# One-column Gelu, Silu and Exp calls around ScalarE's activations in a transformer tower

### What is the reference?

```python
def token_layer(h):                         # four times, 12 heads, width 192
    q, k, v = heads(h @ Wq + bq), heads(h @ Wk + bk), heads(h @ Wv + bv)
    a = softmax(band_mask(q @ k.T / sqrt(dh))) @ v
    h = layer_norm(h + a @ Wo + bo)
    f = gelu(h @ W1 + b1)                   # the change acts here
    return layer_norm(h + f @ W2 + b2)
def last_layer(x):
    q, k, v = rope(x @ W_attn + b_attn)
    y = softmax(causal(q @ k.T)) @ v @ W_proj + b_proj
    scores = sigmoid(x2 @ gate.T)           # x2: the rows after y
    shared = (silu(x2 @ Ws_g.T) * (x2 @ Ws_u.T)) @ Ws_d.T   # and here
    # then the top rows of each expert, its silu(gate) * up, down, scatter-add
```

### Which lines change?

Two small tiles are added, `zero` (one column of zeros, set once by VectorE) and `spare` (two columns for each s), with a semaphore `tb` that counts two per turn. A one-column Gelu (in the causal layer a one-column Silu, behind the gate's Exp) is put in front of the wait for the feed-forward weights and the up-projections, and a one-column Exp behind the Gelus (in the causal layer behind the copy sT), in front of the copy nT.

```diff
@@ -422,6 +422,8 @@
         ve = sbs("ve", [P, T], F32)
         rstd = sbs("rstd", [P, T], F32)
         shift = sbs("shift", [P, T], F32)
+        zero = sb("zero", [P, 1], F32)
+        spare = sbs("spare", [P, 2], F32)
         gw = sb("gw", [P, 2, E], F32)
         xr = sbs("xr", [P, T, XROW], F32)
         sig = sbs("sig", [P, T, E], F32)
@@ -437,9 +439,9 @@
         ctx.callback(sem.close)
         layer_sems = Semaphores(nc)
         tok = Phase(layer_sems, dict(
-            common, am_in=16, ms=1, ml=MASK_LINKS, hb2=1, w1_ps=FC, g=FC, w2_ps=1, r2=1, var2=1, rstd2=1, h2=1,
+            common, tb=2, am_in=16, ms=1, ml=MASK_LINKS, hb2=1, w1_ps=FC, g=FC, w2_ps=1, r2=1, var2=1, rstd2=1, h2=1,
             h_st=16, sl=TOK_STACK_LINKS, fl=MAX_LINKS, bl=TOK_BACK_LINKS, b2=FFN_LINKS), "t",
-            ("h1", "h1T", "r2", "h_st", "xp"))
+            ("h1", "h1T", "r2", "h_st", "xp", "tb"))
         flat_tok = lambda x: x[:].rearrange("p t d -> p (t d)")
         flat_pT = lambda s: pT[s][:].rearrange("p a b -> p (a b)")
 
@@ -778,6 +780,10 @@
                                                 bias=shift[s][:, t:t + 1], scale=rstd[s][:, t:t + 1])
             ph.inc(last, "h1", s)
 
+        def table(ph, B, k, func):
+
+            ph.inc(nc.scalar.activation(spare[B.s][:, k:k + 1], zero[:], func), "tb", B.s)
+
         def scalar_token(ph, act, G, V, F, K, B):
             if K:
                 act_probabilities(ph, act, K)
@@ -791,11 +797,14 @@
                 act_att(ph, act, K)
             if B:
                 s = B.s
+                ph.wait(act, "tb", s, B.it, 0)
+                table(ph, B, 0, ACT.Gelu)
                 act.wait_ge(w_ffn, B.wf)
                 for f in range(FC):
                     ph.wait(act, "w1_ps", s, B.it, f + 1)
                     ph.inc(nc.scalar.activation(flat_pT(s)[:, f * S:(f + 1) * S],
                                                 up_bank(s, f), ACT.Gelu, bias=b1[:, f:f + 1]), "g", s)
+                table(ph, B, 1, ACT.Exp)
             if K:
                 act_h1(ph, act, K)
 
@@ -814,6 +823,8 @@
                 ph.wait(act, "lg_ps", s, B.it)
                 ph.inc(nc.scalar.activation(sig[s][:], bank[1 - s][3][:, 0:T * E].rearrange("p (t e) -> p t e", e=E),
                                             ACT.Exp, scale=-1.0), "ex", s)
+                ph.wait(act, "tb", s, B.it, 0)
+                table(ph, B, 0, ACT.Silu)
                 for f in range(FSC):
                     ph.wait(act, "sh_ps", s, B.it, 2 * f + 1)
                     ph.inc(nc.scalar.activation(flat_pT(s)[:, f * S:(f + 1) * S], up_bank(s, 2 * f), ACT.Silu), "sg", s)
@@ -1256,6 +1268,7 @@
             for s in ST:
                 nc.vector.memset(hTa[s][DC:DC + 1], 1.0)
                 nc.vector.memset(hT[s][DC:DC + 1], 1.0)
+            nc.vector.memset(zero[:], 0.0)
             nc.vector.memset(rstd[0][:], 1.0).then_inc(c_ok, 1)
             dve.wait_ge(c_ok, 9)
 
@@ -1427,10 +1440,10 @@
 
         layer_sems.close()
         car = Phase(sem, dict(
-            common, x0=1, var0=1, rstd0=1, lg_ps=1, ex=1, sig=1, sh_ps=FC, sg=3, sh=3, sT_ps=1, sT=1,
+            common, tb=2, x0=1, var0=1, rstd0=1, lg_ps=1, ex=1, sig=1, sh_ps=FC, sg=3, sh=3, sT_ps=1, sT=1,
             dn_ps=1, y=1, x_st=16, s_st=16, y_st=16, nl=2, nm=1, sl=CAUSAL_STACK_LINKS, fl=MAX_LINKS, bl=CAUSAL_BACK_LINKS,
             b2=SCORE_LINKS), "c",
-            ("h1", "h1T", "y", "sT", "s_st", "x_st", "y_st", "xp"))
+            ("h1", "h1T", "y", "sT", "s_st", "x_st", "y_st", "xp", "tb"))
         y_out = out.rearrange("b s d -> (b s) d")
         with nc.Block() as block:
             @block.sync
```

### What did one profiled run look like?

How to read it: one execution, slowest core, us unless ns; L and a number is a source line. 1 busy time by engine, 2 the same in 40 slices (tenths; PEclk the granted TensorE clock), 3 DMA queues, 4 the chain that set the end, 5 groups by cost and what they waited for, 6 DMA issues and landing times. The chain is left out here.

```text
span 5774.9 us, 118846 instructions
## 1 busy us (share of the span) xinstructions
PE 5122.6 (89%) x41810; PEld 4016.0 (70%) x41810; DVE 3506.6 (61%) x8938; ACT 2515.8 (44%) x4800; POOL 1118.9 (19%) x1056
## 2 busy tenths in 40 slices
PE   0799999999999999999999999699999822899999
PEld 0577777777777777777777777566666622677777
DVE  6566666666666666666666666477777668122222
ACT  0355555555555555555555555355555500111111
POOL 5111111111111111111111111000000002333443
PEclk9999999999999999999999999899999956899999
DMA  6444444444444444444444444244444300233332
GB/s 102 101 97 87 86 98 90 101 87 96 87 87 99 103 85 93 93 84 95 108 86 88 96 86 91 67 93 90 90 92 88 75 12 0 79 81 83 85 83 41
DMA packets 1283993, 488.96 MB, mean 85 GB/s; under 512 B 1086531, under 2 KB 1270560, under 8 KB 1283872
## 3 DMA queue, kind: packets, MB, share of 16 engines
q1 hardware_dynamic: 1256224, 450.68, 35.9%
q0 software_dynamic: 27648, 36.72, 4.1%
HBM read 162.87 MB, written 60.28 MB: 39 GB/s over the span
## 5 line engine op out<-in xcount | busy, mean ns | idle before, releaser
L752 ACT ACTIVATE pT<-banks 128x384 f32<-128x384 f32 x1920 | 923.2, 490 | 656.9 <-PE banks L522 656.2
L960 DVE TENSOR_REDUCE mx<-banks 128x4 f32<-128x768 f32 x768 | 719.5, 950 | 301.1 <-PE banks L504 301.0
L1143 POOL TENSOR_TENSOR rstd<-ve,half 128x2 f32<-128x2 f32 x288 | 218.4, 758 | 3154.6 <-DVE ve L869 3154.6
L502 PE MATMUL banks<-maskb,eyeb 128*128 128x384 bf16 x1920 | 634.5, 330 | 53.4 <-DMA qkT<-stack 25.6
L504 PE MATMUL banks<-qkT 128*128 128x192 bf16 (+2 forms) x3840 | 634.9, 247 | 0.0
L522 PE MATMUL banks<-qkT 128*128 128x192 bf16 (+2 forms) x3840 | 633.8, 247 | 0.0
L620 PE MATMUL banks<-w,pT 128*128 128x192 f32 x3072 | 552.7, 330 | 72.9 <-ACT pT L797 72.9
L620 PEld LDWEIGHTS banks<-w,pT 128*128 128x128 f32 x3072 | 492.8, 190 | 118.0 <-issue 95.3
L520 PE MATMUL banks<-mseq,eyeb 128*128 128x384 bf16 x1536 | 503.0, 327 | 14.4 <-DMA qkT<-mrT 7.2
L1902 PE MATMUL ps_g<-exp_xT,exp_wg 64*128 64x512 f32 x1152 | 478.0, 596 | 1.0 <-ACT exp_xT L1816 1.0
L606 PE MATMUL banks<-nT,w 128*128 128x256 f32 x1920 | 472.4, 382 | 5.3 <-DMA b<-in_b 2.0
(11 more groups left out here) (202 smaller groups left out, 9018.6 us busy)
## 6 DMA issues: line engine op xcount, KB each, us to landing
hcur<-hbuf SPq DMA_DIRECT2D x164, 192.0 KB, 2.6
resid<-hbuf SPq DMA_DIRECT2D x160, 192.0 KB, 2.5
amb<-am_d SPq DMA_DIRECT2D x130, 192.0 KB, 3.1
hbuf<-hout SPq DMA_DIRECT2D x128, 192.0 KB, 2.0
exp_wg<-in_ewg SPq DMA_DIRECT2D x16, 768.0 KB
exp_wu<-in_ewu SPq DMA_DIRECT2D x16, 768.0 KB
exp_wd<-in_ewd SPq DMA_DIRECT2D x16, 576.0 KB
xs<-xr SPq DMA_DIRECT2D x32, 272.0 KB, 2.2
```

The source lines that it names most:

```text
L502: nc.tensor.matmul(dst[:, 0:SCOLS], eyeb[:], maskb[:, masks, :], start=True, stop=False)
L752: ph.inc(nc.scalar.activation(pT[s][:, h % NPT, :], bank[s][h % 2][:, 0:SCOLS], ACT.Exp, scale=SCALE), "p", s)
L960: last = nc.vector.tensor_reduce(mx[s][:, :, at].rearrange("p t h -> p h t"), src[:, :, 0:SCOLS].rearrange("p h (t k) -> p h t k", t=T), A ...
```

### How fast was the old version?

| | before |
|---|---|
| median of 3 runs | 5772.89 us (5765.99 to 5774.48) |
| profiled execution, its own time | 5776.68 us |
| its span | 5774.9 us |
| PE busy | 5122.6 us (89%) |
| DVE busy | 3506.6 us (61%) |
| ACT busy | 2515.8 us (44%) |
| granted TensorE clock, mean | 0.969 |

### Faster or slower?

The kernel now needs 1.8% less time.

The changed kernel takes 5667.58 us (median of 4 runs, 5661.93 to 5671.66); the kernel before took 5770.86 us on the same chips. The ratio is 0.9821, interval 0.9808 to 0.9833: 103 us less (1.8%), and between 96 and 111 us by the interval.

A forecast was written before the change was run, and what follows sets the result against it. The prediction took TensorE to bound both changed stages. Its terms, 72.9 us (token-layer Gelu loads) and 21 us (causal Exp loads), made 94 us at most; taking some 88 us gave 5685 us, range 5665 to 5735.

The forecast's parts named there:

- TensorE bounds both stages, so what it waits for is what can be won: Both changed stages: TensorE runs 90% or more of nearly every slice; only load time it waits for can be won.
- Token layers, 72.9 us from the exposed Gelu loads: Token layers, every second turn: the Gelu load moves into 4.06 us of ScalarE idle time, so 72.9 us of waits go.
- Causal layer, 21 us from the earlier Exp load: Causal layer: Exp load ahead of the nT copy brings the exponentials 0.66 us earlier in 32 turns, 21 us.
- Token layers, nothing from the earlier Exp: Token layers: the first exponential waits for TensorE even behind the load, so moving the Exp load gains nothing.
- way to slower: Gelu loads stay behind their waits, Exps load twice, late nT copy holds TensorE 0.5 us in 160 turns: near 5850 us.
- The discount: Both stages: some 88 us taken of at most 94, since a tenth of waits may reappear or Exp loads be set again.
- the causal term: Causal layer: the 21 us expected from the Exp load placed ahead of the nT copy, 0.66 us in 32 turns.
- the Gelu term: Token layers: the 72.9 us expected from Gelu loads that TensorE waits for, 65 times 1.12 us.

### Why was the prediction right, and where its sizes were off?

**The main cause.** The change saves 103 us of 5770.86, and about 75 us of it is one thing: in 63 token turns of one of the two buffer sets (s = 1), and in two turns of the other, the Gelu load of 1.28 us stood behind the wait for the up-projection. TensorE waited for load and Gelu together, 1.12 us in each of 65 turns, 72.9 us in all. With no added call, only the two waits ahead of the first Gelu exchanged in the s = 1 turns, the kernel took 5694.79 us against 5769.32 us; with the one-column Gelu alone it took 5693.20 us. The call does nothing of its own: put behind the wait for the up-projection it made the kernel 5.8 us slower. It only gives the load an instruction to stand in front of that waits for nothing late. The rest of the gain, 25 us, is the Exp load of the causal layer, moved ahead of the copy nT.

**TensorE bounds both stages, so what it waits for is what can be won.** Right. Its two waits for ScalarE fell by 72.9 and 25.5 us, 98.4 us together, and the time by 103.3 us. The 62 Gelu loads that were hidden already, and the Exp loads of the token layers, were moved or left with no effect.

**Token layers, 72.9 us from the exposed Gelu loads.** Right, a little low. With the waits exchanged 74.5 us went, with the column 76.1 us. The period of a pair of turns explains most of it: 54.13 us before (23.52 + 30.61), 52.96 us with the waits exchanged (26.40 + 26.56), which is 1.17 us for each of 63 pairs, 74 us; the list of waits had 1.12 us. In the two profiled executions the token stage as a whole shrank by more, 79.8 us (3448.0 to 3368.2 us). That pair overstates it: with the Gelu loads left where they were and only the causal layer changed, the same stage took 3446.6 us in its profiled execution, and with only the token layers' Exp loads moved 3444.5 us. The last few microseconds are scatter as far as the runs can tell.

**Causal layer, 21 us from the earlier Exp load.** The mechanism was right and the term too small: with the one-column Exp of the causal layer alone the kernel took 5743.99 us, 25.3 us less, and TensorE's wait for the exponentials fell from 44.6 to 19.5 us, 0.78 us in each of 32 turns where 0.66 us had been forecast (in one turn that was read, from 1.38 to 0.61 us). The forecast added durations, and the rows overlap in two places. The one-column call starts at 4310.34 us and lasts 0.20 us, and the copy nT starts at 4310.45 us: the call costs 0.11 us in the row of instructions, not 0.20. The copy lasts 0.57 us, and the first exponential starts 0.47 us after it; before, the load between the two began only 0.03 us after the copy's end. So the copy slips by less and the exponentials gain more. The Trainium skill, page "ScalarE: Activation LUTs", section "What ACT_TABLE_LOAD costs", has back-to-back ACTIVATEs overlap by some 93 ns; these rows show 0.09 us between the call and the copy and 0.10 us between the copy and the exponential.

**Token layers, nothing from the earlier Exp.** Right: with that call alone the kernel took 5772.17 us against 5769.32 us, ratio 0.9995 to 1.0014. The late nT copy cost nothing either, where the prediction's way to slower had TensorE held by 0.5 us in 160 turns: TensorE waited for it once in that run, 0.7 us, as before the change, and once in the whole change, 1.3 us.

**The discount.** The prediction took 88 us of an upper bound of 94 us, on the ground that a tenth of the waits might come back at VectorE's maxima or in the norm chain, or that Exp loads might be set again at a loop head. This step was mis-sized too: none of it came. TensorE's wait for the row maxima was 11.7 us before and 10.9 us after, its wait for the layer's output from VectorE 10.5 and 10.3 us, and no Exp load stands in front of the real exponentials any more. The time, 5667.58 us, fell near the low end of the range, 5665 to 5735 us, because the sum was taken as a ceiling and was too low: of the 15 us by which the gain exceeds the 88 us, 6 are this discount, 4 the causal term, 3 the Gelu term, and 2 are left over. The measured parts, 76.1 and 25.3 us, add up to 101.4 us, with 103.3 us for the whole. The one-column Silu was not tried by itself; in the causal turns that were read its load was ahead of its wait before and after.

The Trainium skill, page "ScalarE: Activation LUTs", section "Step-by-step: what each stage is for", says that the compiler places the load right before the ACTIVATE. The compiled order agrees. In this kernel one of the ACTIVATE's two waits stands ahead of that load, and which one decides the cost.

### What carries over to other kernels?

Look at the idle time ahead of each table load before counting loads: 65 of 127 Gelu loads had it, and of the Gelu loads only they cost anything; with the one-column calls every load still takes 1.28 us, and none of the Gelus' is waited for. Look one instruction further up as well: the causal layer's Exp loads had no idle time ahead of themselves, but the copy in front of them had 0.86 us, and moving the load across the copy gave 25.3 us. Where a load stands behind a wait, see in the compiled order which of the activation's waits stands ahead of the load, and write them so that it is the one that is met early; that bought 74.5 us here with no one-column call. A one-column call of the function, ahead of the wait and inside idle time, does the same (76.1 us) and does not depend on how the waits are shared out.

### What did the runs show of the hardware?

- A load took 1283 ns each time, whichever function it was for, and the Gelus followed at once: load at 1026.08 us with 1.28 us, Gelu at 1027.37 us. Nor is there a gap in front of a load: the copy before one ends at 1006.94 us and the load starts at 1006.96 us. TensorE's loss per exposed load was 1.12 us by the waits and 1.17 us by the period. The Trainium skill, page "ScalarE: Activation LUTs", section "What ACT_TABLE_LOAD costs", gives 1283 ns for the load and about 1380 ns of drain more for every switch. The first figure agrees; the second is not seen in this kernel, where the Gelu starts 0.01 us after the load's end.
- A one-column ACTIVATE took 203 ns, but where nothing else held the instruction behind it, that one started 0.11 us after it had started.
- With an Exp as the last function ahead of the experts, a load is set in front of the first Silu inside the experts' loop, and it runs seven times. The kernels with the one-column Exp in the causal layer have these seven loads, those without it do not. They cost 9.0 us of ScalarE and nothing of the time: that stage took 1151.1 us before and 1150.7 us after.

```profile
L1836 ACT ACT_TABLE_LOAD x7 | 9.0, 1283 | 0.1
```
